# A decoder layer with 32 experts: the up-projection as one full-precision product instead of three reduced-precision products of split operands

### What is the reference?

```python
sel_logits = jnp.einsum('nd,ed->ne', xt, expert_sel)       # 32 experts
gates = jax.nn.sigmoid(sel_logits)
sel_val, sel_idx = jax.lax.top_k(gates, 4)
gate_full = jnp.zeros_like(gates).at[rows, sel_idx].set(sel_val)
scores = jax.nn.relu(jnp.einsum('nd,edf->nef', xt, keys))  # up-projection, keys (32, 128, 64)
scores = scores * gate_full[:, :, None]
out = jnp.einsum('nef,efv->nv', scores, values)            # down-projection
```

### Which lines change?

The split is dropped: the keys are loaded straight into a float32 tile, `x2T` is copied to a second float32 tile, `x2T_ffn`, by the ScalarE instruction that made the high part, and each block's up-projection is one float32 product. The three operations that made the two low parts and the high part of the keys are gone, with their semaphores.

```diff
-        keys_hi, keys_lo = sb("keys_hi", [P, E * F], f32r), sb("keys_lo", [P, E * F], f32r)
+        keys_sb = sb("keys_sb", [P, E * F])
-        x2T_hi, x2T_lo = sb("x2T_hi", [P, TOK], f32r), sb("x2T_lo", [P, TOK], f32r)
+        x2T_ffn = sb("x2T_ffn", [P, TOK])
...
-            sp.dma_start(gate_bc[:, 0:E * F // TOK, :].rearrange("p b (e f) -> p (b e) f", f=F), keys.rearrange("e d f -> d e f")).then_inc(experts_in, 16)
+            sp.dma_start(keys_sb[:, :].rearrange("p (e f) -> p e f", f=F), keys.rearrange("e d f -> d e f")).then_inc(experts_in, 16)
...
             def hidden_of(f, k):
                 if k == 0:
                     pe.wait_ge(h_set[2], f + 1)
-                    pe.wait_ge(x2T_split, 2 * f + 2)
-                    pe.wait_ge(keys_split, 2)
+                    pe.wait_ge(ffn_in, f + 1)
                     pe.wait_ge(experts_in, 16 * 2)
...
-                hi, lo = keys_hi[:, k * P:(k + 1) * P], keys_lo[:, k * P:(k + 1) * P]
-                mm(HB[k % 2][:, :], hi, x2T_hi[:, :], start=True, stop=False)
-                mm(HB[k % 2][:, :], hi, x2T_lo[:, :], start=False, stop=False)
-                mm(HB[k % 2][:, :], lo, x2T_hi[:, :], start=False, stop=True).then_inc(pe_hid, 1)
+                mm(HB[k % 2][:, :], keys_sb[:, k * P:(k + 1) * P], x2T_ffn[:, :],
+                   start=True, stop=True).then_inc(pe_hid, 1)
...
-                    run(x2T_hi[:, :], x2T[:, :], ACT.Copy).then_inc(x2T_split, 1)
+                    run(x2T_ffn[:, :], x2T[:, :], ACT.Copy).then_inc(ffn_in, 1)
...
-                if t is None and a is not None:
-
-                    act.wait_ge(experts_in, 16 * 2)
-                    run(keys_hi[:, :], gate_bc[:, 0:E * F // TOK, :], ACT.Copy).then_inc(keys_split, 1)
...
-                if t is None and a is not None:
-
-                    dve.wait_ge(experts_in, 16 * 2)
-                    dve.wait_ge(keys_split, 1)
-                    v.tensor_tensor(keys_lo[:, :], gate_bc[:, 0:E * F // TOK, :].rearrange("p b t -> p (b t)"),
-                                    keys_hi[:, :].bitcast(f32), ALU.subtract).then_inc(keys_split, 1)
...
-                    if f is not None and p == 0:
-                        pool.wait_ge(x2T_split, 2 * f + 1)
-                        gp.tensor_tensor(x2T_lo[:, :], x2T[:, :], x2T_hi[:, :].bitcast(f32),
-                                         ALU.subtract).then_inc(x2T_split, 1)
```

More of the change, by code:

```diff
@@ L190, in decoder_layer @@
         gates_in = [sem(f"gates_in{n}") for n in range(len(GATE_PARTS))]
-        keys_split, x2T_split = sem("keys_split"), sem("x2T_split")
+        ffn_in = sem("ffn_in")
         x2c_set, pe_hid, hid_set, pe_y, yT_set, pe_ytok = (sem(n) for n in (
```

### What did one profiled run look like?

One profiled execution on the slowest core, in us unless ns is written; L12 is line 12 of the kernel. 1 busy time (PEld: TensorE's weight loads), 2 busy tenths in 40 slices (PEclk: granted clock), 3 DMA queues, 4 the chain that ended last, 5 costly groups with the idle time before them and its releaser, 6 DMA issues.

```text
span 1147.1 us, 23541 instructions
## 1 busy us (share of the span) xinstructions
PE 1010.3 (88%) x8727; PEld 582.2 (51%) x8727; DVE 777.3 (68%) x1851; ACT 409.4 (36%) x901; POOL 465.3 (41%) x342
## 2 busy tenths in 40 slices
PE   3676799898989989898989989898999989897976
PEld 2344456464555546464555646454555646454543
DVE  1446666868677677768677686877777686867543
ACT  2243424434242433334342443434343343432010
POOL 3345452616254362716345262715435271623100
PEclk8578889999999999999999999999999999999968
DMA  6000160805225070714316080523407070432452
GB/s 144 1 19 2 30 139 11 168 10 113 54 64 112 19 157 9 148 28 93 74 39 137 9 167 9 126 41 79 97 21 155 9 164 12 98 60 63 97 111 56
DMA packets 71402, 84.44 MB, mean 74 GB/s; under 512 B 9392, under 2 KB 37968, under 8 KB 71376
## 3 DMA queue, kind: packets, MB, share of 16 engines
q1 hardware_dynamic: 71376, 84.08, 34.7%
HBM read 78.83 MB, written 5.24 MB: 73 GB/s over the span
## 4 chain that ended last, share of the span: by engine, by line
PE 59%; DVE 13%; POOL 10%; issue 8%; ACT 5%; DMA 3%; SPq 1%; DVEq 0%; POOLq 0%; ACTq 0%
PE expert_sum L361 15%; PE hid L347 6%; PE attn L472 5%; POOL q_exp L874 5%; PE attn L508 4%; PE hid L349 4%; PE hid L348 4%; PE attn L331 4%; PE ret L497 3%; PE ret L331 3%; DVE probs L812 2%; POOL probs L894 2%; DMA gate_bc<-gate_rows 2%; ACT v_pad L556 2%; DVE hidden L710 2%
## 5 line engine op out<-in xcount | busy, mean ns | idle before, releaser
L361 PE MATMUL expert_sum<-hidden,vals_sb 128*128 128x512 f32 x512 | 269.9, 609 | 26.1 <-DVE hidden L710 26.1
L710 DVE SCALAR_TENSOR_TENSOR hidden<-hid,gate_bc 128x512 f32<-128x512 f32 x256 | 175.1, 684 | 118.1 <-PE hid L349 108.9
L894 POOL TENSOR_TENSOR probs<-probs,row_max 128x512 f32<-128x512 f32 x128 | 133.6, 1044 | 245.8 <-DVE row_max L815 245.8
L874 POOL TENSOR_TENSOR k_exp<-kT,const 128x1024 f32<-128x1024 f32 x64 | 120.8, 1898 | 269.1 <-ACT kT L585 269.1
L625 ACT ACTIVATE probs<-probs 128x512 f32<-128x512 f32 x128 | 80.7, 630 | 256.8 <-POOL probs L894 256.8
L347 PE MATMUL hid<-x2T_hi,keys_hi 128*128 128x512 f32 x256 | 144.3, 564 | 1.4 <-DVE h_tok L835 0.8
L812 DVE TENSOR_TENSOR probs<-attn,const 128x512 f32<-128x512 f32 x128 | 87.5, 683 | 80.7 <-PE attn L472 80.7
L361 PEld LDWEIGHTS expert_sum<-hidden,vals_sb 128*128 128x128 f32 x512 | 95.4, 192 | 59.5 <-DVE hidden L710 28.9
L874 POOL TENSOR_TENSOR q_exp<-q2T,const 128x1024 f32<-128x1024 f32 x64 | 120.8, 1898 | 8.4 <-PE ret L497 7.2
L508 PE MATMUL attn<-const,probs 128*128 128x128 f32 x512 | 77.3, 290 | 40.1 <-ACT probs L625 40.1
L508 PEld LDWEIGHTS attn<-const,probs 128*128 128x128 f32 x512 | 60.9, 147 | 88.0 <-ACT probs L625 66.1
(11 more groups left out here) (118 smaller groups left out, 1396.4 us busy)
## 6 DMA issues: line engine op xcount, KB each, us to landing
gate_bc<-gate_rows SPq DMA_DIRECT2D x32, 1024.0 KB, 16.1
gate_bc<-gate_rows SPq DMA_DIRECT2D x64, 256.0 KB, 4.6
gate_bc<-gate_rows SPq DMA_DIRECT2D x32, 512.0 KB, 8.6
x_tok<-in_x SPq DMA_DIRECT2D x16, 256.0 KB, 2.8
c_tok<-in_ctx SPq DMA_DIRECT2D x16, 256.0 KB, 2.9
out<-out_tok SPq DMA_DIRECT2D x16, 256.0 KB, 14.8
gate_rows<-gatesT SPq DMA_DIRECT2D x16, 64.0 KB
const<-in_consts SPq DMA_DIRECT2D x1, 549.0 KB, 3.9
```

What stands on the lines that cost most here:

```text
L361: mm(Y[:, :], vals_sb[:, k, :], hidden[k % 2][:, :], start=(k == 0), stop=(k == BLOCKS - 1)).then_inc(pe_y, 1)
L710: v.scalar_tensor_tensor(out=hidden[k % 2][:, :], in0=HB[k % 2][:, :], scalar=0.0, in1=gate_bc[:, k, :], op0=ALU.max, op1=ALU.mult).then_i ...
L874: gp.tensor_tensor(dst[:, p % 2, :, :], heads, pick, ALU.mult).then_inc(done, 1)
L894: gp.tensor_tensor(s, s, top, ALU.subtract).then_inc(shifted, 1)
```

### How fast was the old version?

| | |
|---|---|
| time, median of 3 runs | 1149.77 us (1147.55 to 1150.38) |
| profiled execution, its own time | 1148.91 us |
| its span in the trace | 1147.1 us |
| mean granted TensorE clock | 0.954 |
| TensorE products (PE) busy | 1010.3 us (88%) |
| TensorE weight loads (PEld) busy | 582.2 us (51%) |
| VectorE (DVE) busy | 777.3 us (68%) |
| GpSimd (POOL) busy | 465.3 us (41%) |
| ScalarE (ACT) busy | 409.4 us (36%) |
| down-projections, L361, 2 passes for each of 256 blocks | 269.9 us |
| up-projections, L347, L348, L349, 256 each | 144.3, 102.1, 102.3 us |
| low part of the tile, L897 on GpSimd, 16 times | 1.27 us each |

### Did it help?

Change in run time: +1.2%.

The kernel got slower: 1162.21 us median (1161.84 to 1166.38) against 1150.08 us, a ratio of 1.0118 with a 95% interval of 1.0100 to 1.0136. The span of the profiled execution grew from 1147.1 to 1160.3 us.

The account below looks back on a forecast made before the run. TensorE, busy for 88% of the span, was taken to set the pace through its up- and down-projections. Products +33 us, GpSimd -11 us and start -3 us gave +19 us: 1168 us, range 1151 to 1182 us.

Parts of the forecast that it names:

- the savings: Time given back: 11 us from GpSimd's dropped operation over about 14 turns and 3 us from the keys' splitting at the start.
- The price of a block: Up-projection on TensorE: 0.89 to 1.05 us behind small tiles, 0.70 to 0.86 us elsewhere, 0.16 us more in either place.
- The strongest way to the other side: Full-precision up-projection pays no extra behind small tiles; ten blocks cost nothing more, time about 1142 us; chance of faster 0.09.
- How many blocks count: Three of a tile's 16 up-projection blocks vanish beside a VectorE wait; 13 x 16 x 0.16 us adds about 33 us.
- What dropping GpSimd's operation gave back: Without the low half (1.27 us, 16 times), TensorE's 0.78 us wait for the expansion goes: 11 us over about 14 turns.
- The split of the keys: At the start, splitting the keys, 1.81 us on ScalarE and 1.65 us on VectorE, leaves the chain: 3.4 us.

### Why the prediction came out as it did: right in direction and mechanism, its terms too large

**The main cause.** The kernel is slower because one full-precision product costs TensorE more than the three reduced-precision products that it replaced, in a loop where TensorE sets the pace. With only the products exchanged, and all work of the split kept, the kernel took 1172.25 us instead of 1148.09 us, a ratio of 1.0209 (1.0181 to 1.0238). In the chain of waits a block of 128 hidden units went from 0.70 to 0.86 us, and from 0.89 to 1.06 us where products on small tiles of the array stand just before it. TensorE's granted clock was 1.00 over the 13 full turns of the loop in both kernels, so the clock is not the cause. What the change saved elsewhere gave back less than half of this, and the changed kernel ended at a ratio of 1.0118 (1.0100 to 1.0136).

The forecast of +19 us against about +12 us measured is closer than its terms: the products were charged 33 us and cost 24 us, the savings were put at 14 us and came to about 10 us (1172.25 against 1162.21 us). The two errors cancel in part, which is luck.

**The price of a block** was forecast as +0.16 us in either place, and measured as +0.16 to +0.17 us. The forecast took it from the down-projection, which has the same shape and type and already stood in the profile: 0.86 us, and 1.05 us behind small tiles. The strongest way to the other side, that a full-precision product would not pay the extra behind small tiles, is excluded by the 1.06 us. (It spoke of ten blocks; in the trace eleven of a turn's 16 stand behind small tiles. With the same price in both places the sum does not change.) The Trainium skill says under "FP8 and Floating Point Precision", section "TensorE Precision Notes", that true FP32 takes four passes through the array. This trace agrees roughly: 0.86 us is 3.7 times the 0.23 us of one float32r product.

**How many blocks count** was the step that failed in size. The forecast let three of a tile's 16 blocks vanish in waits and charged 13 blocks in 16 tiles, +33 us; with the products alone exchanged it was +24 us. In the 13 full turns between the second and the fifteenth transpose of the gates, all 16 blocks of each turn, longer by 0.16 us, make 33.3 us of longer products; by the forecast 27.0 us of them (13 blocks a turn) should have counted, and 22.7 us did. The groups of TensorE's instructions in these 13 turns show where the rest went, as idle time that shrank. These are the lines of the kernel before and, below, of the kernel with only the products exchanged; the number behind the second bar is the idle time before the group.

```profile
L361 PE MATMUL expert_sum<-hidden,vals_sb 128*128 128x512 f32 x416 | 215.0, 598 | 18.9 <-DVE hidden L710 18.9
L317 PE MATMUL attn<-const,x_tok 128*128 128x128 f32 x152 | 23.5, 277 | 7.4 <-DVE x_tok L701 7.3
L486 PE MATMUL hid<-const,gates 128*128 128x128 f32 x14 | 4.6, 326 | 7.1 <-DVE hidden L710 7.1
```

```profile
L360 PE MATMUL expert_sum<-hidden,vals_sb 128*128 128x512 f32 x416 | 215.1, 599 | 12.8 <-DVE hidden L709 12.8
L318 PE MATMUL attn<-const,x_tok 128*128 128x128 f32 x152 | 23.5, 277 | 5.3 <-DVE x_tok L700 5.3
L485 PE MATMUL hid<-const,gates 128*128 128x128 f32 x14 | 4.6, 326 | 4.8 <-DVE hidden L709 4.8
```

6.1 us before the down-projections, 2.1 us before the transposes (L317) and 2.3 us before the gates: 10.5 us in all, nearly the whole difference between 33.3 and 22.7 us. One block in each of 13 turns is 2.1 us, so these are three blocks, one and one. Per turn 1.76 us were left, the price of 11 blocks, not 13. Beside the three blocks at the first wait for VectorE, one more vanished in the wait for the layer norm's output (`x_tok`) and one in the wait ahead of the gates' transpose. Both waits stood in the profile of before. And the loop has 13 full turns; the other three tiles, charged in full, added only 0.7 us to the span of the profiled execution (23.4 us in all).

**What dropping GpSimd's operation gave back** was forecast as 11 us, from an idle time of 0.78 us in each of 14 turns. Between the kernel with only the products exchanged and the kernel after, the 13 turns differ by that operation, and they got 7.2 us shorter (868.04 to 860.80 us), 0.63 us in the median turn. With the operation alone left out of the kernel before, the time fell by 0.7% (ratio 0.9930, 0.9906 to 0.9955), about 8 us; its median turn got 0.66 us shorter, but three turns got 1.0 to 1.4 us longer instead, with a granted clock that fell to 0.50 behind a wait, so that in the profiled execution the 13 turns gained only 2.3 of 7.2 us. TensorE's idle time of 0.78 us did vanish, but only part of it arrived. VectorE's operation on the first block, held up by the up-projection before, was now held up by the gates, which go out to DRAM and back to reach all partitions; it started only 0.16 us sooner (8.36 instead of 8.52 us behind the gates' transpose). The other 0.47 us of the turn's 0.63 us came from an instruction that the forecast had not looked at: the norm of the output tile on VectorE, 1.58 us for four instructions before and 1.11 us after, no longer runs into GpSimd's expansion.

**The split of the keys** was forecast to give back 3.4 us at the start, the durations of its two operations. The chain over that stretch got 2.3 us shorter (4.38 to 2.07 us), since an operation on ScalarE and a product that had run beside the splitting then stood on it.

**The tempting explanation falls.** DMA went from 3% to 10% of the chain of waits, which reads as if the gates' transfer were the loss. But with the products alone exchanged DMA stayed at 3% and the time rose most; with GpSimd's operation alone left out DMA rose to 12% and the time fell. With the gates of the first two blocks taken from data that is there early, the changed kernel's 13 turns took 853.80 instead of 860.80 us, and 845.32 us in the kernel before: the wait is worth 7.0 us, it caps the gain, and without it the change still costs 8.5 us in the turns.

**What stays open.** That the 0.16 us and the 0.47 us make up the gain per turn is read from the traces and was not tried apart. The kernel before ran about 4 us faster with the early gates, outside the turns; its trace shows a wait for the gates that is gone in the last tiles (3.24 us down to 0.31 us) and a granted clock that no longer falls behind it, each read from one profiled execution. What decides whether the clock falls behind such a wait is open.

### What carries over to other kernels?

Price a product by a neighbour of the same shape and type in the same trace, and look at what stands before it: here that gave the cost of a block to within 0.01 us. Then go through every wait of that engine in one turn, not only the largest, since each hides a block that lies ahead of it. Work taken off a helper engine shortens a wait only up to the next thing that ends it, though it can also free another engine that it held up; a growing share of the chain names that next thing, not a loss.

### What did the runs show that was not expected?

VectorE's output norm and GpSimd's expansion got in each other's way. The lines of the tile `out_tok` give the durations in ns (min/median/max), in the kernel before and in the kernel after.

```profile
L701 DVE TENSOR_SCALAR out_tok<-h_tok,moments,rstd x64: 332/334/812, 213.5 to 1144.0; 128x128 f32<-128x128 f32 x64
```

```profile
L694 DVE TENSOR_SCALAR out_tok<-h_tok,moments,rstd x64: 337/342/347, 211.4 to 1157.3; 128x128 f32<-128x128 f32 x64
```

In the kernel before, the first of the four instructions of a turn began while GpSimd's expansion ran. Here are that instruction and, from GpSimd's timeline, the expansion:

```profile
604.92 0.81 DVE L701 TENSOR_SCALAR out_tok<-h_tok,moments,rstd 128x128 f32<-128x128 f32 x1
603.75 1.90 POOL L874 TENSOR_TENSOR k_exp<-kT,const 128x1024 f32<-128x1024 f32 x1
```

The expansion ended at 605.65 us, and the instruction of the norm at 605.73 us, just behind it. With the products alone exchanged the norm's group starts 0.16 us later in a turn, and its longest instruction is 0.16 us shorter (0.652 us), as it must be if the expansion's end releases it. In the kernel after, the expansion ends before the norm starts (609.49 and 610.03 us), and no instruction takes more than 0.35 us. The Trainium skill says under "SBUF — State Buffer", section "Who interferes with whom", that VectorE and GpSimd share a pair of ports as an exclusive lock, which `tensor_scalar` can take, and that the later of the two is blocked until the other ends. The traces agree in that the instruction ends with the expansion; that it ends only 0.08 us behind it, where an undisturbed one takes 0.33 us, leaves open whether it was blocked as a whole. With GpSimd's operation alone left out of the kernel before, no instruction of the norm takes more than 0.348 us. No run moved the expansion alone.

A second point: the extra that a full-array product pays behind small-tile products, 0.19 to 0.20 us, is the same for a float32r product (0.43 against 0.23 us) and a float32 product (1.06 against 0.86 us), so it is paid once for the block, not once for each of its three products or two instructions. What makes it is not shown.
